# Output projections of two attention layers from high and low halves of their operands, three products of rounded type each

## The chip, the cores and the metric

The kernel runs on one core of a Trainium2 chip. The core has five engines with queues of their own: TensorE (PE in the profile, its weight loads PEld), VectorE (DVE), ScalarE (ACT), GpSimd (POOL) and SyncE (SP), which here issues most transfers. They wait for each other through semaphores. The metric is the device time of one execution in microseconds.

## The reference

32 sequences of 64 tokens with 256 channels go through two layers of three sublayers each, all with a residual. The first layer is: cross attention with 16 heads to 256 context tokens of 128 channels, with an output projection `Wo`; causal self attention with 16 heads and an output projection `w_proj`; a feed-forward network with quantised weights and activations. The second is: cross attention with a single head, causal self attention without output projection, and a mixture of 32 experts with 2 shared ones. Ahead of each sublayer stands a layer normalisation. The two output projections:

```python
O = jnp.einsum('bhqk,bkhd->bqhd', attn, V).reshape(B, xN, DIM)
return O @ Wo.T          # layer 0, cross attention, 256 x 256
...
y = y.transpose(0, 2, 1, 3).reshape(B, S, D)
return y @ w_proj + b_proj   # layer 0, self attention, 256 x 256
```

## The kernel before

The work is cut into 16 pairs of sequences, each 128 tokens, one per partition. X (128 x 16 x 256) stays on the chip. The six sublayers run one after the other, and each engine has an order written out by hand: `in_turn` strings the layers together, so that the end of one and the beginning of the next overlap.

Within a sublayer the pairs are pipelined in bodies: `body(i, ...)` does the middle part of pair i, the front part of pair i+1 (normalised input, projections) and the tail of pair i-1. `long_pipeline` has bodies -1 to 17; bodies 2 to 13 are a loop. The tail of a pair in the cross attention is: `mixed` turns the mixed values back, VectorE divides by the denominators (`normalise`, On), TensorE transposes On (`tail2`, into bank FB), ScalarE copies it to SBUF (`ot_out`, OnT, L708), TensorE multiplies it with `wo` (`tail3`, L500, two matmuls of type float32 with 256 columns), and VectorE adds the result to X (`add_x`, L598). In the cross attention TensorE's order about it is `tail2`, `turn(i, 5)`, `kproj(i+1, 1)`, `tail3`, `turn(i, 6)`, `scores(i+1, 0)`; VectorE's is `turned(i, 5)`, `ln_dve2` (h, L225), `add_x`, `turned(i-1, 6)` of the next body, `rowmax`.

In the first self attention the tail is the same, with `ot_out` at L1160, `tail3` at L987 and `add_x` at L1079. TensorE's order is `scores(i, 1)`, `vproj`, `turn(i, 0)`, `tail2`, the transposes of h, `pv(i, 0)`, `tail3`, and then the next body's `scores(i+1, 0)`. VectorE's is `add_x`, `mask(i, 0)`, `ln_dve`, `normalise`, `ln_dve2`, `mask(i, 1)`, `v_out(i+1)` (L1052, four additions).

`kproj` and `vproj` of the cross attention already work on halves: `cxh` and `cxl` are the context rounded to type float32r and the rest of it, `wkvh` and `wkvl` the same of the weights, and each product is the sum of three matmuls (L474 to L476, L485 to L487). ScalarE also sums the absolute values of the raw quantised weights in bodies of the first pairs (`weight_part`, L715).

Of the kernel before, what the change touches and what calls it, by code (L numbers as in the profile page):

```python
# [4 lines left out]
F32 = mybir.dt.float32  # L5
F32R = mybir.dt.float32r
# [5 lines left out]
P = 128  # L12
# [102 lines left out]
def build(nc, io, out):  # L115
    with ExitStack() as ctx:
# [132 lines left out]

        Vs = sb("Vs", [P, 2, HEADS // 2, 2, 2 * HD + 2])  # L250
# [51 lines left out]
def self_buffers(sb):  # L302

    HP = HEADS // 4
    return dict(
        Qs=sb("Qs25", [P, 2, HALF, P]), KT=sb("KT25", [P, 2, HALF, P]), Kbd=sb("Kbd25", [P, 2, HALF, 2, 4 * SEQ]),
        Sm=sb("Sm25", [P, 2, 8 * SEQ]), Pr=sb("Pr25", [P, 2, 8 * SEQ]), PT=sb("PT25", [P, 2, HP, P]),
        mx=sb("mx25", [P, 2, 8]), rden=sb("rden25", [P, HEADS]), On=sb("On25", [P, 2, DIM]),
        OnT=sb("OnT25", [P, 2, HALF, P]), xb=sb("xb25", [P, 2, DIM]), nst=sb("nst25", [P, 2, 6]),
        nmv=sb("nmv25", [P, 2, 2]), neps=sb("neps25", [P, 2, 1]))  # L310


def cross_heads(nc, ctx, env):
# [23 lines left out]
    OnT = sb("OnT", [P, 2, HALF, P])  # L337
# [4 lines left out]
    absw = sb("absw3", [P, 2 * INNER]); part = sb("part3", [P, 3])  # L342
# [11 lines left out]
    c_rd = sem("c_rd"); c_on = sem("c_on"); c_t2 = sem("c_t2"); c_t2e = sem("c_t2e"); c_wo = sem("c_wo")  # L354
# [4 lines left out]
    g["s_q3"] = s_q3; g["c_exp"] = c_exp; g["c_ke"] = c_ke; g["c_ve"] = c_ve; g["c_te"] = c_te; g["c_on"] = c_on  # L359
# [37 lines left out]
    def tensor(eng):  # L397
# [167 lines left out]
    def vector(eng):  # L565
# [29 lines left out]

        def add_x(t):
            eng.wait_ge(c_wo, t + 1)
            eng.tensor_tensor(X[:, t, :], ps[:, FB, 0:DIM], X[:, t, :], ALU.add).then_inc(s_xdone, 1)  # L598

        def body(i, u, front, mid, tail, late, ld):  # L600
# [28 lines left out]
            if mid:  # L629
                turned(i, 2)  # L630
                rowmax(i, 4)
                turned(i, 3)
                rowmax(i, 5)
                rowmax(i, 6)
                turned(i, 4)
                rowmax(i, 7)
                turned(i, 5)
            if further(i):
                ln_dve2(eng, 0, i + 2, u)
            elif closing(i):  # L640
                ln_dve2(eng, 1, 0, v)
# [25 lines left out]
    def scalar(eng):  # L667
# [49 lines left out]

        def body(i, u, front, mid, tail, late, ld):
# [54 lines left out]
    def gpsimd(eng):  # L773
# [3 lines left out]
        eng.memset(magic[:, :], ROUND).then_inc(q_m, 1)  # L777

# [43 lines left out]
        def body(i, u, front, mid, tail, late, ld):  # L822
# [24 lines left out]
def self_heads(nc, ctx, env, layer):  # L847
# [13 lines left out]
    bqs = g["bqs"][layer]  # L861
    wproj, bproj = g["wproj"], g["bproj"]
# [4 lines left out]
    Qs, KT, Kbd, Sm, Pr, PT, mx, rden, On, OnT, xb, nst, nmv, neps = (own[k] for k in (  # L867
        "Qs", "KT", "Kbd", "Sm", "Pr", "PT", "mx", "rden", "On", "OnT", "xb", "nst", "nmv", "neps"))
# [11 lines left out]
                "te": 2, "pv": 2, "rd": 1, "on": 1, "t2": 1, "t2e": 1, "wo": 1, "xb": 1}  # L880
# [19 lines left out]
    a_t2 = counter("t2", 1, "tensor"); a_t2e = counter("t2e", 1, "scalar"); a_wo = counter("wo", 2, "tensor")  # L900
    a_xb = counter("xb")

    def tensor(eng):
# [125 lines left out]
    def vector(eng):  # L1029
# [44 lines left out]

        def add_x(t, u):
# [20 lines left out]
        def body(i, u, front, mid, tail, late, ld):  # L1096
# [36 lines left out]
    def scalar(eng):  # L1133
# [59 lines left out]
    def gpsimd(eng):  # L1193
# [5 lines left out]
        eng.wait_ge(s_mask4, 1)  # L1199

# [1302 lines left out]
```

## Time and profile before

| | us |
|---|---|
| Median of 3 runs (lowest, highest) | 1292.93 (1290.94, 1304.84) |
| Profiled execution, its own time | 1292.72 |
| Its span, first to last instruction | 1290.9 |
| TensorE busy | 1203.8 (93%) |
| TensorE's weight loads busy | 985.2 (76%) |
| VectorE busy | 805.8 (62%) |
| ScalarE busy | 639.8 (50%) |
| GpSimd busy | 559.0 (43%) |
| Mean granted clock of TensorE | 0.985 |

Stretches in steady run: the cross attention from about 57 to 255 us, with TensorE busy for 189.06 of 197.70 us and VectorE for 159.61; the first self attention from about 285 to 398 us, with TensorE busy for 107.75 of 113.00 us and VectorE for 79.82. In both the granted clock is 1.00.

The span and what lies around it make the profiled execution's own time. A busy matmul is shown with its latency, so matmuls that follow each other closely overlap in the rows: what one costs its successors is the distance between two starts. Times in the rows are counted from the span's start.

### The profile page before, as it was taken

Reading aid. Unit: us, or ns where it says so; the run is one execution under the profiler, and the core shown is the slowest. Engines: PE = TensorE matmul, PEld = TensorE weight load, DVE = VectorE, ACT = ScalarE, POOL = GpSimd, SP = SyncE. Lnnn points to the kernel's source line nnn. Section 1 sums busy time; section 2 is a strip of 40 time slices with the busy share of each in tenths; the row PEclk is TensorE's granted clock in tenths of the full one; section 3 lists DMA queues with packets and bytes.
Section 4 is the critical chain, followed back from the end, with each engine's and each line's share of the span. In section 5 each row is a group of like instructions: output and inputs, shape, how many; then the busy total and the mean of one; then the engine's idle time right before and its main releaser. Section 6 shows DMA issues by size and latency. Waiting matters only on the chain.

```text
span 1290.9 us, 31700 instructions
## 1 busy us (share of the span) xinstructions
PE 1203.8 (93%) x10556; PEld 985.2 (76%) x10564; DVE 805.8 (62%) x1769; ACT 639.8 (50%) x1389; POOL 559.0 (43%) x833
## 2 busy tenths in 40 slices
PE   6899999979997778998998999999999999999998
PEld 5677777757774446877776888888888888888887
DVE  4688888757776885648997776444444544444444
ACT  5766666634544886545555343433433433433333
POOL 2244444467774443548886423323323233233232
PEclk9899999989999998999998999999999999999999
DMA  8200000000000000210000133332333333333332
GB/s 283 60 18 16 16 16 8 2 1 2 0 0 33 1 0 16 68 42 2 0 1 1 44 117 116 106 110 100 114 114 110 109 133 107 114 114 103 110 99 77
DMA packets 34041, 80.13 MB, mean 62 GB/s; under 512 B 4416, under 2 KB 12096, under 8 KB 33984
## 3 DMA queue, kind: packets, MB, share of 16 engines
q1 hardware_dynamic: 32800, 78.09, 18.7%
q10 hardware_dynamic: 1184, 1.31, 0.3%
q8 instruction: 32, 0.52, 0.2%
q14 instruction: 25, 0.20, 0.1%
HBM read 77.03 MB, written 2.36 MB: 62 GB/s over the span
## 4 chain that ended last, share of the span: by engine, by line
PE 78%; DVE 8%; issue 5%; POOL 4%; ACT 4%; DMA 0%; DVEq 0%; POOLq 0%; ACTq 0%; SPq 0%
PE ps L2158 10%; PE ps L2160 10%; PE ps L2159 10%; PE ps L2179 5%; PE ps L2181 5%; PE ps L2180 5%; PE ps L421 4%; PE ps L968 3%; PE ps L436 3%; PE ps L409 3%; PE ps L959 2%; POOL Sm L1204 2%; PE ps L947 2%; PE ps L938 2%; PE ps L975 2%
## 5 line engine op out<-in xcount | busy, mean ns | idle before, releaser
L2417 POOL TENSOR_TENSOR sw<-sg,wb 128x512 f32<-128x512 f32 x136 | 176.9, 1301 | 392.2 <-ACT sg L2268 354.8
L2337 DVE TENSOR_TENSOR a<-sw,ps 128x512 f32<-128x512 f32 x136 | 93.5, 687 | 231.2 <-POOL sw L2417 230.9
L2273 ACT ACTIVATE ah<-a 128x512 fp32r<-128x512 f32 x136 | 86.1, 633 | 292.9 <-DVE a L2337 266.4
L2158 PE MATMUL ps<-Hh,wh 128*128 128x512 f32 x544 | 217.4, 400 | 0.3 <-issue 0.3
L2160 PE MATMUL ps<-Hh,wl 128*128 128x512 f32 x544 | 215.8, 397 | 0.0
L2159 PE MATMUL ps<-Hl,wh 128*128 128x512 f32 x544 | 215.8, 397 | 0.0
L2179 PE MATMUL ps<-wh,ah 128*128 128x256 f32 x544 | 153.8, 283 | 0.1
L2181 PE MATMUL ps<-wh,al 128*128 128x256 f32 x544 | 152.8, 281 | 0.0
L2180 PE MATMUL ps<-wl,ah 128*128 128x256 f32 x544 | 152.2, 280 | 0.0
L2341 DVE TENSOR_TENSOR al<-a,ah 128x512 fp32r<-128x512 f32 x136 | 96.3, 708 | 61.5 <-ACT ah L2273 58.1
L674 ACT ACTIVATE Pr<-ps,mx 128x256 f32<-128x256 f32 x256 | 103.9, 479 | 61.2 <-DVE mx L575 61.2
L2160 PEld LDWEIGHTS ps<-Hh,wl 128*128 128x128 f32 x544 | 102.7, 189 | 25.4
L2159 PEld LDWEIGHTS ps<-Hl,wh 128*128 128x128 f32 x544 | 103.0, 189 | 18.9
L2158 PEld LDWEIGHTS ps<-Hh,wh 128*128 128x128 f32 x544 | 103.0, 189 | 18.8 <-issue 0.5
L581 DVE COPY PT<-ps 128x512 f32<-128x512 f32 x128 | 88.3, 690 | 31.5 <-PE ps L421 29.3
L2180 PEld LDWEIGHTS ps<-wl,ah 128*128 128x128 f32 x544 | 102.7, 189 | 5.8
L2179 PEld LDWEIGHTS ps<-wh,ah 128*128 128x128 f32 x544 | 102.1, 188 | 6.5 <-DVE al L2341 0.3
L2268 ACT ACTIVATE sg<-ps 128x512 f32<-128x512 f32 x136 | 81.1, 597 | 47.7 <-PE ps L2160 46.8
L2181 PEld LDWEIGHTS ps<-wh,al 128*128 128x128 f32 x544 | 102.2, 188 | 0.0
L421 PE MATMUL ps<-ident,Pr 128*128 128x128 f32 x512 | 80.6, 280 | 13.2 <-DVE PT L581 12.5
L575 DVE TENSOR_REDUCE mx<-ps 128x2 f32<-128x512 f32 x128 | 83.3, 683 | 15.2 <-PE ps L409 15.0
L1204 POOL TENSOR_TENSOR Sm<-Sm,mx 128x512 f32<-128x512 f32 x64 | 66.8, 1043 | 49.7 <-DVE mx L1044 49.4
(227 smaller groups left out, 2443.1 us busy)
## 6 DMA issues: line engine op xcount, KB each, us to landing
wb<-token_weights SPq DMA_DIRECT2D x64, 512.0 KB, 3.6
raw<-in_ew SPq DMA_DIRECT2D x66, 384.0 KB, 3.0
cT<-in_ctxT SPq DMA_DIRECT2D x16, 256.0 KB, 2.7
cx<-in_ctxT SPq DMA_DIRECT2D x15, 256.0 KB, 2.7
X<-in_x SPq DMA_DIRECT2D x1, 1536.0 KB, 7.5
wqkv<-in_wqkv SPq DMA_DIRECT2D x2, 768.0 KB, 5.5
raw3g<-in_wg SPq DMA_DIRECT2D x1, 1024.0 KB, 5.4
raw3u<-in_wu SPq DMA_DIRECT2D x1, 1024.0 KB, 7.6
```

Of the source, the lines that this page charges most:

```text
L421: ins = eng.transpose(ps[:, TB, (2 * b + kt) * P:(2 * b + kt + 1) * P], Pr[:, k % NP, b, kt * P:(kt + 1) * P], ident[:, :])
L674: ins = eng.activation(Pr[:, k % NP, b, :], ps[:, k % NP, b * CTX:(b + 1) * CTX], ACT.Exp, bias=mx[:, k % NP, b:b + 1])
L1204: eng.tensor_tensor(S, S, mx[:, k, :].unsqueeze(2).to_broadcast([P, 8, SEQ]), ALU.add).then_inc(a_sub, 1)
L2158: eng.matmul(ps[:, bank, :], wh[:, u, w], HhT[:, c, cols], start=(c == 0), stop=False)
L2159: eng.matmul(ps[:, bank, :], wh[:, u, w], HlT[:, c, cols], start=False, stop=False)
L2160: ins = eng.matmul(ps[:, bank, :], wl[:, u, w], HhT[:, c, cols], start=False, stop=(c == 1))
L2179: eng.matmul(block, ah[:, tt, w], wh[:, u, DN], start=first and j % 2 == 0, stop=False)
L2180: eng.matmul(block, ah[:, tt, w], wl[:, u, DN], start=False, stop=False)
L2181: ins = eng.matmul(block, al[:, tt, w], wh[:, u, DN], start=False, stop=last and j % 2 == 1)
L2337: eng.tensor_tensor(a[:, tt, :], sw[:, tt, :], ps[:, UB[tt], :], ALU.mult).then_inc(m_a, 1)
L2341: eng.tensor_tensor(al[:, tt, :], a[:, tt, :], ah[:, tt, :].bitcast(F32), ALU.subtract).then_inc(m_al, 1)
L2417: eng.tensor_tensor(sw[:, tt, :], sg[:, tt, :], wb[:, u, tt * UT:(tt + 1) * UT], ALU.mult).then_inc(m_sw, 1)
```

## The change

Both operands of the two output projections are split. ScalarE's `ot_out` now writes OnTh of type float32r. A new VectorE step `ot_low` reads the transposed values from PSUM again, subtracts OnTh and writes OnTl. The weights are split once: ScalarE copies `wo` to `woh` (`out_high`, in body 0 of the cross attention) and GpSimd writes the rest `wol` (`out_low`); for `wproj` the same is done at the opening of the self attention. `tail3` waits for `ot_low` and issues three matmuls for each half of the inner dimension in place of one. The absolute values of `weight_part` are written to the self attention's Kbd buffer and no longer to a tile of their own.

```diff
@@ tensor, cross attention
         def tail3(t, u):
-            eng.wait_ge(c_t2e, t + 1)
+            eng.wait_ge(c_t2l, t + 1)
             if known(t, 1):
-                eng.wait_ge(s_const, all_consts)
+                eng.wait_ge(c_w, 4)
             for c in range(HALF):
-                ins = eng.matmul(ps[:, FB, 0:DIM], OnT[:, u, c, :], wo[:, c, :],
-                                 start=(c == 0), stop=(c == 1))
+                eng.matmul(ps[:, FB, 0:DIM], OnTh[:, u, c, :], woh[:, c, :], start=(c == 0), stop=False)
+                eng.matmul(ps[:, FB, 0:DIM], OnTl[:, u, c, :], woh[:, c, :], start=False, stop=False)
+                ins = eng.matmul(ps[:, FB, 0:DIM], OnTh[:, u, c, :], wol[:, c, :], start=False, stop=(c == 1))
             ins.then_inc(c_wo, 1)
@@ vector, cross attention
+        def ot_low(t, u):
+            eng.wait_ge(c_t2e, t + 1)
+            reach(eng, c_wo, t - 1)
+            eng.tensor_tensor(OnTl[:, u, :, :], ps[:, FB, 0:DIM].rearrange("p (c n) -> p c n", c=HALF),
+                              OnTh[:, u, :, :].bitcast(F32), ALU.subtract).then_inc(c_t2l, 1)
...
                 turned(i, 5)
+            if tail:
+                ot_low(i - 1, v)
             if further(i):
                 ln_dve2(eng, 0, i + 2, u)
@@ scalar, cross attention
-            eng.activation(OnT[:, u, :, :], ps[:, FB, 0:DIM], ACT.Copy).then_inc(c_t2e, 1)
+            eng.activation(OnTh[:, u, :, :], ps[:, FB, 0:DIM], ACT.Copy).then_inc(c_t2e, 1)
+
+        def out_high():
+            eng.wait_ge(s_const, all_consts)
+            eng.wait_ge(c_w, 2)
+            eng.activation(woh[:, :, :], wo[:, :, :], ACT.Copy).then_inc(c_w, 1)
...
+            if front and known(i, 1):
+                out_high()
@@ gpsimd, cross attention
+        def out_low():
+            eng.wait_ge(c_w, 3)
+            eng.tensor_tensor(wol[:, :, :], wo[:, :, :], woh[:, :, :].bitcast(F32), ALU.subtract).then_inc(c_w, 1)
...
                 ln_pool(eng, 1, 0, v)
+            if front and known(i, 1):
+                out_low()
@@ tensor, self attention
         def tail3(t, u):
-            eng.wait_ge(a_t2e, given(a_t2e) + t + 1)
+            if known(t, 1):
+                eng.wait_ge(c_w, 6)
+            eng.wait_ge(a_t2l, given(a_t2l) + t + 1)
             eng.wait_ge(s_xdone, given(s_xdone) + base + t)
...
-                ins = eng.matmul(ps[:, FB, DIM:2 * DIM], OnT[:, u, c, :], wproj[:, c, :],
-                                 start=(c == 0), stop=(c == 1))
+                eng.matmul(out, OnTh[:, u, c, :], wph[:, c, :], start=(c == 0), stop=False)
+                eng.matmul(out, OnTl[:, u, c, :], wph[:, c, :], start=False, stop=False)
+                ins = eng.matmul(out, OnTh[:, u, c, :], wpl[:, c, :], start=False, stop=(c == 1))
@@ vector, self attention
             if front:
                 v_out(i + 1, v)
+            if tail and proj:
+                ot_low(i - 1, v)
@@ scalar, self attention, opening
                 eng.wait_ge(s_w1, late)
+                if proj:
+                    eng.wait_ge(c_w, 4)
+                    eng.activation(wph[:, :, :], wproj[:, :, :], ACT.Copy).then_inc(c_w, 1)
@@ gpsimd, self attention, ahead of the first body
+        if proj:
+            eng.wait_ge(c_w, 5)
+            eng.tensor_tensor(wpl[:, :, :], wproj[:, :, :], wph[:, :, :].bitcast(F32), ALU.subtract).then_inc(c_w, 1)
```

TensorE in the loop of the cross attention, before and then after (`tail3` is L500 before, L502 to L504 after; L474 to L476 before and L476 to L478 after are `kproj`, L421 and L423 the transposes `turn`):

```order
L476 MATMUL ps<-cxh,wkvl 128x512
L500 MATMUL ps<-wo,OnT 128x256 x2
L417 REGISTER_ALU
L421 MATMUL ps<-ident,Pr 128x128 x4
L366 REGISTER_ALU
L409 MATMUL ps<-KT,Qbd 128x256 x8
```

```order
L478 MATMUL ps<-cxh,wkvl 128x512
L502 MATMUL ps<-woh,OnTh 128x256
L503 MATMUL ps<-woh,OnTl 128x256
L504 MATMUL ps<-wol,OnTh 128x256
L502 MATMUL ps<-woh,OnTh 128x256
L503 MATMUL ps<-woh,OnTl 128x256
L504 MATMUL ps<-wol,OnTh 128x256
L419 REGISTER_ALU
L423 MATMUL ps<-ident,Pr 128x128 x4
```

The two matmuls have become six; what stands around them is as it was.

VectorE at the same place, before and after (`turned(i, 5)` is the COPY, then `ln_dve2` and `add_x`):

```order
L581 COPY PT<-ps 128x512
L225 TENSOR_SCALAR h<-X,lnmv,lnrs 128x256
L598 ISA
L598 TENSOR_TENSOR X<-ps,X 128x256
L366 REGISTER_ALU
```

```order
L584 COPY PT<-ps 128x512
L602 TENSOR_TENSOR OnTl<-ps,OnTh 128x256
L225 TENSOR_SCALAR h<-X,lnmv,lnrs 128x256
L607 ISA
L607 TENSOR_TENSOR X<-ps,X 128x256
L368 REGISTER_ALU
```

`ot_low` (L602) stands between the copy and `ln_dve2`.

VectorE in the loop of the first self attention, before and after (`ln_dve2`, `mask(i, 1)`, `v_out`, `add_x`):

```order
L1038 TENSOR_TENSOR Sm<-ps,causal 128x512
L1044 TENSOR_REDUCE mx<-Sm 128x8
L1048 REGISTER_ALU
L1052 TENSOR_TENSOR Vs<-ps,bv 64x8x16 x4
L1079 ISA
L1079 TENSOR_TENSOR X<-ps,xb 128x256
```

```order
L1070 TENSOR_TENSOR Sm<-ps,causal 128x512
L1076 TENSOR_REDUCE mx<-Sm 128x8
L1080 REGISTER_ALU
L1084 TENSOR_TENSOR Vs<-ps,bv 64x8x16 x4
L1110 TENSOR_TENSOR OnTl<-ps,OnTh 128x256
L1117 ISA
L1117 TENSOR_TENSOR X<-ps,xb 128x256
```

`ot_low` (L1110) has come behind the four additions of `v_out` and ahead of the next body's `add_x`.

## Rows read from the trace of the kernel before

**Rows 1.** The page's part 4: the chain that ended last, shares by engine.

```profile
PE 78%; DVE 8%; issue 5%; POOL 4%; ACT 4%; DMA 0%; DVEq 0%; POOLq 0%; ACTq 0%; SPq 0%
```

**Rows 2.** The chain, first layer's cross attention, one pair: start us, us, what.

```profile
217.81 0.86 PE ps L500 x4
...
220.82 1.27 DVE mx L575 x2
...
222.70 0.14 issue
```

**Rows 3.** The chain, first self attention, one pair.

```profile
331.10 0.60 ACT PT L1144
...
332.50 1.06 PE ps L987 x4
```

**Rows 4.** The timeline, PE, cross attention: start us, us, group [idle <-releaser].

```profile
202.44 1.02 PE L500 MATMUL ps<-wo,OnT 128*128 128x256 f32 x4
...
208.76 0.39 PE L485 MATMUL ps<-wkvh,cxh 128*128 128x256 f32 x1
...
208.99 0.28 PE L486 MATMUL ps<-wkvh,cxl 128*128 128x256 f32 x1
...
209.58 0.60 PE L421 MATMUL ps<-ident,Pr 128*128 128x128 f32 x4
...
217.65 1.03 PE L500 MATMUL ps<-wo,OnT 128*128 128x256 f32 x4
```

**Rows 5.** The timeline, DVE, cross attention.

```profile
217.17 0.69 DVE L581 COPY PT<-ps 128x512 f32<-128x512 f32 x1 [0.21 <-PE ps L421]
...
217.77 0.63 DVE L225 TENSOR_SCALAR h<-X,lnmv,lnrs 128x256 f32 x1
```

**Rows 6.** The timeline, ACT, cross attention, first pair and a later one.

```profile
24.54 0.84 ACT L674 ACTIVATE Pr<-ps,mx 128x256 f32<-128x256 f32 x2 [1.49 <-DVE mx L575]
...
216.53 0.38 ACT L708 ACTIVATE OnT<-ps 128x256 f32<-128x256 f32 x1 [0.23 <-PE ps L237]
```

**Rows 7.** The groups by line, whole span: busy us, mean ns | idle.

```profile
L598 DVE TENSOR_TENSOR X<-ps,X 128x256 f32 (+1 forms) x16 | 6.8, 424 | 9.9 <-PE ps L500 9.9
...
L781 POOL TENSOR_TENSOR cxl<-cx,cxh 128x512 fp32r<-128x512 f32 x15 | 19.1, 1276 | 0.0
```

**Rows 8.** The timeline, PE, first self attention.

```profile
324.29 1.13 PE L987 MATMUL ps<-wproj,OnT 128*128 128x256 f32 x4
...
332.43 1.13 PE L987 MATMUL ps<-wproj,OnT 128*128 128x256 f32 x4
...
333.50 0.66 PE L938 MATMUL ps<-Kbd,Qs 64*64 64x256 f32 x8
```

**Rows 9.** The timeline, DVE, first self attention.

```profile
321.51 0.71 DVE L225 TENSOR_SCALAR h<-X,lnmv,lnrs 128x256 f32 x1
...
323.47 1.24 DVE L1052 TENSOR_TENSOR Vs<-ps,bv 64x128 f32<-64x128 f32 x4
...
329.66 0.41 DVE L225 TENSOR_SCALAR h<-X,lnmv,lnrs 128x256 f32 x1
...
331.30 1.24 DVE L1052 TENSOR_TENSOR Vs<-ps,bv 64x128 f32<-64x128 f32 x4
```

**Rows 10.** The timeline, PE, end of the cross attention.

```profile
261.61 1.13 PE L500 MATMUL ps<-wo,OnT 128*128 128x256 f32 x4
...
262.65 0.63 PE L421 MATMUL ps<-ident,Pr 128*128 128x128 f32 x4
...
275.02 2.07 PE L500 MATMUL ps<-wo,OnT 128*128 128x256 f32 x4 [0.47 <-ACT OnT L708]
```

**Rows 11.** The timeline, DVE, end of the cross attention.

```profile
261.81 0.69 DVE L581 COPY PT<-ps 128x512 f32<-128x512 f32 x1 [0.22 <-PE ps L421]
```

**Rows 12.** The timeline, PE, end of the first self attention.

```profile
412.71 1.13 PE L987 MATMUL ps<-wproj,OnT 128*128 128x256 f32 x4 [0.47 <-ACT OnT L1160]
```

**Rows 13.** Two stretches of 2 us: busy by engine, then granted clock (PEclk).

```profile
270.00:272.00 2.00, 0.72 (x33) 0.56 (x34) 0.51 (x1) 0.60 (x1) 1.69 (x3) 0.87 0.00 0
```

More of the change, by code:

```diff
@@ L248, in ln_act @@
             eng.activation(hT[:, u, :, :], ps[:, bank, 0:DIM], ACT.Copy).then_inc(ln_hT, 1)
+        wproj_h = sb("wprojh", [P, 2, DIM], F32R); wproj_l = sb("wprojl", [P, 2, DIM], F32R)
         Vs = sb("Vs", [P, 2, HEADS // 2, 2, 2 * HD + 2])
@@ L308, in self_buffers @@
         mx=sb("mx25", [P, 2, 8]), rden=sb("rden25", [P, HEADS]), On=sb("On25", [P, 2, DIM]),
-        OnT=sb("OnT25", [P, 2, HALF, P]), xb=sb("xb25", [P, 2, DIM]), nst=sb("nst25", [P, 2, 6]),
+        OnTh=sb("OnTh25", [P, 2, HALF, P], F32R), OnTl=sb("OnTl25", [P, 2, HALF, P], F32R), xb=sb("xb25", [P, 2, DIM]), nst=sb("nst25", [P, 2, 6]),
         nmv=sb("nmv25", [P, 2, 2]), neps=sb("neps25", [P, 2, 1]))
@@ L336, in cross_heads @@
     On = sb("On", [P, 2, DIM])
-    OnT = sb("OnT", [P, 2, HALF, P])
+    OnTh = sb("OnTh", [P, 2, HALF, P], F32R); OnTl = sb("OnTl", [P, 2, HALF, P], F32R)
+    woh = sb("woh", [P, 2, DIM], F32R); wol = sb("wol", [P, 2, DIM], F32R)
     raw3 = [sb("raw3g", [P, 2, INNER]), sb("raw3u", [P, 2, INNER]), sb("raw3d", [P, 8, DIM])]
@@ L341, in cross_heads @@
     rounded = sb("rounded3", [P, 3, QW]); magic = sb("magic", [P, 1])
-    absw = sb("absw3", [P, 2 * INNER]); part = sb("part3", [P, 3])
+    absw = g["self"]["Kbd"][:, :, :, :, :].rearrange("p u h b k -> p (u h b k)"); part = sb("part3", [P, 3])
     wq3, wsc, wrs, ones = g["wq3"], g["wsc"], g["wrs"], g["ones"]
@@ L714, in weight_part @@
                 eng.wait_ge(q_part, n)
-            eng.activation(absw[:, :], raw3[n][:, :, :].rearrange("p c n -> p (c n)"), ACT.Abs,
+            eng.activation(absw, raw3[n][:, :, :].rearrange("p c n -> p (c n)"), ACT.Abs,
                            accum_out=part[:, n:n + 1]).then_inc(q_part, 1)
@@ L861, in self_heads @@
     bqs = g["bqs"][layer]
+    wph, wpl, c_w = g["wproj_h"], g["wproj_l"], g["c_w"]
     wproj, bproj = g["wproj"], g["bproj"]
@@ L866, in self_heads @@
     own = g["self"]
-    Qs, KT, Kbd, Sm, Pr, PT, mx, rden, On, OnT, xb, nst, nmv, neps = (own[k] for k in (
-        "Qs", "KT", "Kbd", "Sm", "Pr", "PT", "mx", "rden", "On", "OnT", "xb", "nst", "nmv", "neps"))
+    Qs, KT, Kbd, Sm, Pr, PT, mx, rden, On, OnTh, OnTl, xb, nst, nmv, neps = (own[k] for k in (
+        "Qs", "KT", "Kbd", "Sm", "Pr", "PT", "mx", "rden", "On", "OnTh", "OnTl", "xb", "nst", "nmv", "neps"))
     mask4, s_mask4 = g["mask4"], g["s_mask4"]
@@ L900, in self_heads @@
     a_t2 = counter("t2", 1, "tensor"); a_t2e = counter("t2e", 1, "scalar"); a_wo = counter("wo", 2, "tensor")
+    a_t2l = counter("t2l")
     a_xb = counter("xb")
@@ L1073, in normalise, with ot_low @@
                 ALU.mult).then_inc(a_on, 1)
+        def ot_low(t, u):
+            eng.wait_ge(a_t2e, given(a_t2e) + t + 1)
+            eng.wait_ge(a_wo, given(a_wo) + t - 1)
+            eng.tensor_tensor(OnTl[:, u, :, :], ps[:, FB, 0:DIM].rearrange("p (c n) -> p c n", c=HALF),
+                              OnTh[:, u, :, :].bitcast(F32), ALU.subtract).then_inc(a_t2l, 1)
         def add_x(t, u):
@@ L1159, in ot_out @@
             eng.wait_ge(a_wo, given(a_wo) + t - 1)
-            eng.activation(OnT[:, u, :, :], ps[:, FB, 0:DIM], ACT.Copy).then_inc(a_t2e, 1)
+            eng.activation(OnTh[:, u, :, :], ps[:, FB, 0:DIM], ACT.Copy).then_inc(a_t2e, 1)
         def body(i, u, front, mid, tail, late, ld):
```

7 lines of the change are left out of this document (4 added, 3 removed).

## The prediction

> **What bounds the kernel now.** I read the page first: its part 4 puts 78% of the chain that ended last on TensorE and 8% on VectorE [rows 1]. So a TensorE microsecond is normally worth a microsecond. The change touches one step only, the output projection of a pair of sequences (`tail3`), in two of the six stages, so I read those two from the inside: first the chain of waits for one pair of each stage, then the timelines of the engines around `tail3`.
>
> In the cross attention one pair takes 15.2 us, from one `tail3` at 202.44 to the next at 217.65 [rows 4]. `tail3` (L500) stands in the chain with its full 0.86 us; later in the pair the chain leaves TensorE for the row maxima on VectorE, 1.27 us, and comes back through a hand-over of 0.14 us [rows 2]. That VectorE piece begins only when TensorE's scores are there, and the scores stand behind `tail3`. Whatever delays `tail3` delays everything. In the first self attention one pair takes 8.1 us, from 324.29 to 332.43 [rows 8]; `tail3` (L987) is again in the chain with 1.06 us, and the only break per pair is ScalarE's PT copy, 0.60 us, ahead of it [rows 3]. Neither stage has a wait behind `tail3` that began earlier and could swallow a delay. I look for three things: what the six rounded matmuls cost against the two full ones; when the new VectorE step can end; and when TensorE wants its result.
>
> **The matmuls.** The kernel already does this kind of product: six rounded 128x256 matmuls of `vproj`. They start at 208.76, the second follows 0.23 us later, and what comes behind them starts at 209.58: 0.82 us for six, 0.23 for the first and about 0.12 for each other [rows 4]. The two full ones take 0.86 us in the cross attention [rows 2] and 333.50 - 332.43 = 1.07 us in the self attention, where they pay for their first weight load too [rows 8]. With the wait that is now in front, the first weight load can't be done ahead, so I take 0.82 in both. Gain: 0.04 us a pair in the cross attention, 0.25 in the self attention. The Trainium skill (FP8 and Floating Point Precision, TensorE Precision Notes) says that a true FP32 product takes four passes through the array and a reduced one a single pass; three products would then cost three quarters, a gain of some 0.21 us on each `tail3` as an estimate from that page. The trace agrees only in part: the spacing of 0.12 is that of one pass, but the first matmul's load takes most of the gain away.
>
> **The wait in the cross attention.** `tail3` must now wait for `ot_low` on VectorE, which stands behind the copy `turned(i, 5)`. Before, it waited only for ScalarE's OnT copy, done at 216.91 [rows 6]. `turned` starts at 217.17 and the next VectorE step at 217.77 [rows 5], so `ot_low` can't start before 217.77. It reads 128x256 from PSUM and as much from SBUF and writes SBUF, the shape of the residual add L598: 0.42 us [rows 7]. Its end is 218.19. The hand-over to TensorE is between nothing and the 0.14 of [rows 2]; I take 0.10. `tail3` starts at 218.29 and not at 217.65: 0.64 us later (0.54 to 0.68). Less 0.04 that is 0.60 a pair (0.50 to 0.64). Behind the waiting `tail3` TensorE has `turn(i, 6)` and the next scores, and for these wait VectorE (the residual add, PT, the maxima) and through them ScalarE's exponentials. All shift together. Pairs in steady run: the bodies 2 to 14, 13 of them; body 1 is held up by ScalarE's sums over the raw weights and I cost it at nothing. 13 x 0.60 = **7.8 us** (6.5 to 8.3).
>
> The body of the last pair has no `kproj` between `turn(i, 5)` and `tail3`, so TensorE comes earlier: at 261.61, and goes on at 262.65 [rows 10]. VectorE starts the copy at 261.81 [rows 11]; 0.60 until the next, 0.42 and 0.10 give 262.93, 1.32 late; six matmuls take 0.22 less than the 1.04. **1.1 us** (1.0 to 1.2).
>
> **The wait in the self attention.** Here `ot_low` is last in VectorE's body, behind the four additions of `v_out`. VectorE's piece from the end of `pv` on has one length in one body and another in the next, since the normalisation L225 takes 0.71 in one and 0.41 in the other. In the first kind `v_out` starts at 323.47 and takes 1.24 [rows 9]; with 0.42 and 0.10 `tail3` can start at 325.23, against 324.29 [rows 8]: 0.94 late. In the second kind 331.30 + 1.24 + 0.42 + 0.10 = 333.06 against 332.43: 0.63 late. Mean 0.78, less the gain of 0.25: 0.53 a pair. Bodies 1 to 14 lie on the chain: 14 x 0.53 = **7.5 us**. Bounds: all of the second kind with no hand-over, 0.28 (3.9 us); all of the first with 0.14, 0.73 (10.2 us). The last body has no `v_out`, and I cost it at nothing.
>
> **The two last pairs.** In each stage pair 15 is finished alone, with every step in line: the extra step costs 0.42 and two hand-overs, some 0.55. Against this stand shorter matmuls. In the cross attention L500 ran 2.07 there [rows 10], at the lower of the clock's two levels (the stretch before has a mean granted clock of 0.87, [rows 13]); six rounded ones would take some 1.6, twice the 0.82. That about cancels: +0.1. In the self attention 1.13 [rows 12] becomes about 0.9: +0.3. Together **0.4 us** (-0.4 to 1.0).
>
> **The weights, once.** Two ScalarE copies and two GpSimd subtractions of 128x512 are added, and the self attention's GpSimd queue now holds its first normalisation behind one. A subtraction of this size took 1.28 [rows 7]; the copy is bounded by two exponentials, 0.84. ScalarE's first copy falls in front of an idle time of 1.49 us in pair 0 [rows 6]; GpSimd holds no step of pair 0 behind its own; the second couple falls where TensorE is already 1.1 late. Taken at nothing; without that cover up to 2 x 0.84 + 2 x 1.28 = 4.2 us. The absolute sums of the raw weights move to another tile and keep their size and place: nothing.
>
> **Sum.** 7.8 + 1.1 + 7.5 + 0.4 = 16.8 us on the profiled execution's 1292.72, which is the median of the runs (1292.93): **1309.5 us**, 1.3% slower. The bounds add up to 11.0 and 24.8: 1303.7 to 1317.5.
>
> **Rivals.** 1. *Only one stage pays.* In one stage TensorE's delay falls into a wait that another engine would have caused anyway, and only about half of the sum is left: 1292.7 + 8 to 9 = 1301.5. For it: the chain of the cross attention does leave TensorE for VectorE once a pair. Against: that piece starts with the scores, which are behind `tail3`. 13%.
>
> 2. *The wait isn't there, only the cheaper matmuls are.* Place: `tail3` in both stages. It decides if VectorE's piece ends before TensorE comes, which needs it 0.63 to 0.94 us shorter than [rows 9] has it, 0.64 in [rows 5]. Then each pair gains: 13 x 0.04 + 14 x 0.25 = 4.0, giving 1289, not slower. The page's three quarters with no first load to pay would give 27 x 0.21 = 5.7 us by its figures, about 1287. Against it stands the plain order on VectorE. 5%.
>
> 3. *More than the sum.* `ot_low` is stretched as L225 is, by 0.30 us (0.71 against 0.41, [rows 9]), while GpSimd works: 27 x 0.30 = 8.1, 1317.6; or the added waits around the end of the cross attention let the clock fall earlier than in the stretch of [rows 13], and some 5 us of TensorE's work run at half speed, 1314. Against the first: L598 and its like read PSUM too and keep to 0.42. 10%.
>
> The forecast keeps 72%. The change does what it says; the instructions added are all there in the order.
>
> **Numbers.** A run of this kernel can tell about 1%, 12.9 us, from no change. Above 1305.9 lie nearly all of the forecast (0.70) and rival 3 (0.10); within 1% lie rival 1, most of rival 2 and the low end of the forecast, 0.18; faster by over 1% would need more than the page's rule gives: 0.02. The range runs from 1300 to 1318: the bounds of the forecast, most of rivals 1 and 3.
>
> **What would show it.** In the profile after: idle time of TensorE in front of L502 and in front of the self attention's six, 0.5 to 0.9 us each, released by VectorE's OnTl; the pair's period at 15.8 us in the cross attention (15.2 now) and 8.7 in the self attention (8.1 now); the six matmuls at 0.8 us. The stages behind the first self attention keep their length. I am wrong if the period of a stage stays (rival 1), if no such idle time is shown (rival 2), or if `ot_low` has a mean well over 0.42 us or the clock is lower in a stretch where it was full (rival 3).

## The result and the profile after

| | before | after |
|---|---|---|
| Median in us (lowest, highest; runs) | 1292.03 (four runs on the same chip) | 1311.85 (1310.06, 1313.83; 4) |
| Profiled execution, its own time | 1292.72 | 1313.83 |
| Its span | 1290.9 | 1311.8 |
| TensorE busy | 1203.8 | 1207.8 |
| VectorE busy | 805.8 | 815.2 |
| Mean granted clock | 0.985 | 0.981 |

The ratio is 1.0141, 95% interval 1.0114 to 1.0169 (the two medians alone give 1.0153): the change costs about 1.4%. TensorE is busy for only 4 us more of the 20.9 us of span. The rest is waiting.

The waits of TensorE in the steady stretches, first 57 to 262 us (cross attention), then 295 to 400 us (self attention). Columns: engine, tile and line, what was waited for; total us, times, longest us. The last row is the kernel before, 57 to 255 us.

```profile
PE ps L423 <- DVE PT L584: 8.5, 14, 1.5
PE ps L502 <- DVE OnTl L602: 5.5, 13, 0.4
...
PE ps L1018 <- DVE OnTl L1110: 8.3, 11, 0.9
PE ps L987 <- ACT PT L1184: 3.8, 11, 0.3
...
PE ps L421 <- DVE PT L581: 8.5, 14, 1.5
```

The second and third row are new, each a wait for `ot_low`. The first, for VectorE's PT, is as long in the kernel before, 8.5 us. The fourth, for ScalarE's PT, stands in the chain before too [rows 3].

The timeline of TensorE in the cross attention (start us, us, group, idle before it and its releaser):

```profile
206.94 0.38 PE L502 MATMUL ps<-woh,OnTh 128*128 128x256 f32 x1 [0.42 <-DVE OnTl L602]
...
222.71 0.38 PE L502 MATMUL ps<-woh,OnTh 128*128 128x256 f32 x1 [0.42 <-DVE OnTl L602]
222.93 0.28 PE L503 MATMUL ps<-woh,OnTl 128*128 128x256 f32 x1
...
223.40 0.28 PE L504 MATMUL ps<-wol,OnTh 128*128 128x256 f32 x1
223.52 0.60 PE L423 MATMUL ps<-ident,Pr 128*128 128x128 f32 x4
```

and of VectorE beside it:

```profile
221.63 0.69 DVE L584 COPY PT<-ps 128x512 f32<-128x512 f32 x1 [0.22 <-PE ps L423]
222.24 0.41 DVE L602 TENSOR_TENSOR OnTl<-ps,OnTh 128x256 fp32r<-128x256 f32 x1
222.57 0.40 DVE L225 TENSOR_SCALAR h<-X,lnmv,lnrs 128x256 f32 x1
```

A pair takes 222.71 - 206.94 = 15.77 us, against 15.21 in [rows 4]. `ot_low` ends at 222.65 and `tail3` starts 0.06 later. From the start of VectorE's copy to `tail3` there are 1.08 us; before there were 217.65 - 217.17 = 0.48 [rows 4, 5]. So `tail3` is 0.60 late. From the first of the six matmuls to what follows them it is 222.71 to 223.52, 0.81 against 0.86. That leaves +0.55 a pair.

The chain of waits shows the same piece, one pair earlier, from the other side (start us, us, what). VectorE's new step is now a link:

```profile
206.01 0.47 issue
206.47 0.42 DVE OnTl L602
...
206.94 0.38 PE ps L502
```

The self attention, TensorE and then VectorE:

```profile
335.42 0.38 PE L1018 MATMUL ps<-wprojh,OnTh 128*128 128x256 f32 x1 [0.92 <-DVE OnTl L1110]
...
336.11 0.28 PE L1020 MATMUL ps<-wprojl,OnTh 128*128 128x256 f32 x1
336.32 0.66 PE L966 MATMUL ps<-Kbd,Qs 64*64 64x256 f32 x8
...
344.09 0.38 PE L1018 MATMUL ps<-wprojh,OnTh 128*128 128x256 f32 x1 [0.61 <-DVE OnTl L1110]
```

```profile
333.60 1.24 DVE L1084 TENSOR_TENSOR Vs<-ps,bv 64x128 f32<-64x128 f32 x4
334.86 0.42 DVE L1110 TENSOR_TENSOR OnTl<-ps,OnTh 128x256 fp32r<-128x256 f32 x1
```

From the start of `v_out` to `tail3` there are now 1.82 us. Before there were 324.29 - 323.47 = 0.82 in one body and 332.43 - 331.30 = 1.13 in the next [rows 8, 9]. `tail3` is 1.00 and 0.69 late. The six take 336.32 - 335.42 = 0.90, not 0.81: the last of them is followed 0.21 later by the scores, which work on 64 x 64 tiles, where in the cross attention transposes follow after 0.12.

Where the 20.9 us of span went, from the starts of `tail3` in the timelines (us; "again" and "third" are the two repeats told of below):

| Stretch | before | after | after again | after third |
|---|---|---|---|---|
| up to pair 1's `tail3` | 65.43 | 65.09 | 65.04 | 65.16 |
| 12 steady pairs, cross attention | 182.57 | 189.04 | 189.11 | 189.12 |
| its last two pairs | 27.02 | 28.83 | 28.86 | 29.55 |
| to the self attention's first | 16.69 | 17.18 | 17.90 | 17.23 |
| 13 pairs, self attention | 105.88 | 114.17 | 114.25 | 114.26 |
| to pair 14's, in body 15 | 7.13 | 7.70 | 7.10 | 7.10 |
| last pair | 7.99 | 10.76 | 10.69 | 8.46 |
| all that follows | 878.19 | 879.03 | 878.25 | 876.32 |
| span | 1290.9 | 1311.8 | 1311.2 | 1307.2 |

Two rows hold 14.8 of the 20.9: the steady pairs of the two stages. They are the same to 0.1 us in each profile of after, and a second profile of before has 182.70 and 105.88. Most of the others differ from one execution to the next by more than that. The last pair shows why; stretches of 3 us, busy time by engine, then the granted clock, after:

```profile
417.00:420.00 3.00, 1.96 (x28) 1.50 (x29) 2.19 (x7) 0.73 (x2) 1.74 (x3) 0.91 0.00 0
420.00:423.00 3.00, 2.65 (x24) 2.21 (x23) 2.59 (x10) 1.50 (x3) 1.53 (x3) 0.50 0.00 0
423.00:426.00 3.00, 2.28 (x9) 1.12 (x8) 1.69 (x7) 1.78 (x3) 1.46 (x5) 0.50 0.00 0
```

Here TensorE had the lower level of its clock (0.50, 1.2 GHz of 2.4) for some 9 us, at the change of stage.

### The profile page after: what moved, and what is told of

The parts are those of the page before. It is cut to its first block, busy times and chain, and to the rows that moved or that the text cites. A ratio compares the mean times of both kernels' runs of the same rounds, so it can differ in the third digit from the quotient of the medians.

```text
span 1311.8 us, 31905 instructions
## 1 busy us (share of the span) xinstructions
PE 1207.8 (92%) x10628; PEld 988.1 (75%) x10628; DVE 815.2 (62%) x1801; ACT 641.2 (49%) x1391; POOL 562.0 (43%) x835
## 4 chain that ended last, share of the span: by engine, by line
PE 74%; DVE 10%; issue 7%; ACT 4%; POOL 4%; DVEq 0%; DMA 0%; ACTq 0%; POOLq 0%; SPq 0%
PE ps L2204 10%; PE ps L2206 10%; PE ps L2205 10%; PE ps L2225 5%; PE ps L2227 5%; PE ps L2226 5%; PE ps L423 4%; PE ps L996 3%; PE ps L438 3%; PE ps L411 3%; POOL Sm L1250 2%; DVE mx L578 1%; PE ps L975 1%; POOL Kbd L1257 1%; PE ps L987 1%
## 5 line engine op out<-in xcount | busy, mean ns | idle before, releaser
L423 PE MATMUL ps<-ident,Pr 128*128 128x128 f32 x512 | 79.7, 278 | 14.5 <-DVE PT L584 13.8
L578 DVE TENSOR_REDUCE mx<-ps 128x2 f32<-128x512 f32 x128 | 83.3, 683 | 15.2 <-PE ps L411 15.1
```

Source lines behind the costliest of these rows:

```text
L423: ins = eng.transpose(ps[:, TB, (2 * b + kt) * P:(2 * b + kt + 1) * P], Pr[:, k % NP, b, kt * P:(kt + 1) * P], ident[:, :])
L578: eng.tensor_reduce(mx[:, k % NP, :], ps[:, k % NP, :].rearrange("p (a n) -> p a n", a=2), AX.X, ALU.max, negate=True).then_inc(c_max, 1)
```

## The experiments

Steady pairs, in us each, from the starts of `tail3` (the self attention has two kinds of body that alternate). The ratio is to the kernel before on the same chip; runs is the number of executions:

| Kernel | cross | self | runs | ratio (95%) |
|---|---|---|---|---|
| before | 15.21 | 8.145 | | |
| after | 15.75 | 8.98 / 8.67 | 4 | 1.0141 (1.0114, 1.0169) |
| e1_cross_only | 15.76 | 8.145 | 4 | 1.0080 (1.0050, 1.0111) |
| e2_self_only | 15.22 | 9.00 / 8.68 | 4 | 1.0073 (1.0050, 1.0096) |
| e3_wait_only | 15.91 | 9.15 / 8.83 | 4 | 1.0192 (1.0145, 1.0238) |
| e4_matmuls_only | 15.07 | 7.99 | 10 | 0.9978 (0.9953, 1.0002) |
| e5_moved | 15.08 | 8.11 | 12 | 0.9984 (0.9965, 1.0004) |
| e8_behind_scores | 15.08 | 7.85 / 8.21 | 12 | 0.9992 (0.9981, 1.0002) |

**One stage at a time.** In `e1_cross_only` the self attention is as before, in `e2_self_only` the cross attention:

```diff
 e1_cross_only, self attention
-            eng.wait_ge(a_t2l, given(a_t2l) + t + 1)
+            eng.wait_ge(a_t2e, given(a_t2e) + t + 1)
...
-                ins = eng.matmul(out, OnTh[:, u, c, :], wpl[:, c, :], start=False, stop=(c == 1))
+                ins = eng.matmul(ps[:, FB, DIM:2 * DIM], OnTh[:, u, c, :], wproj[:, c, :],
+                                 start=(c == 0), stop=(c == 1))
...
-            if tail and proj:
-                ot_low(i - 1, v)
```

> Only the cross attention's output projection is changed; the first self attention's is as before. If each stage pays its own wait, the cross attention's period stays at 15.77 us (15.22 before), the self attention's goes back to 8.14, and the total is 0.55 x 12 for the steady pairs plus 1.2 and 0.6 for the last two, about 8 us over the kernel before: 1300. If only the self attention paid (rival 1), it is within 2 us of before. If the granted clock is what costs, the mean granted clock is under 0.985 and the periods of the steady pairs explain only part of the difference.

> Only the first self attention's output projection is changed. If each stage pays its own wait, the self attention's bodies take 8.98 and 8.67 us by turns (8.14 before), the cross attention's 15.22, and the total is 0.64 x 13 plus 0.6 and 0.5 for the last pairs, about 9.4 us over before: 1301.5; together with the cross attention alone this must give the whole. With a lower granted clock where this sublayer ends, up to 3 us more.

Measured: 1304.03 us (1300.01 to 1305.59) and 1302.22 (1301.75 to 1302.81), against 1293.29 for the kernel before on that chip. The changed stage has the period of after, the other that of before, to 0.02 us. Over their steady pairs the two cost 6.5 and 8.6 us, 15.1 together, where after has 14.8: the stages pay each for itself, and their costs add. The spans, +11.0 and +9.2, come to 20.2 of the 20.9, but there the sum is in part chance: `e1_cross_only` was expected at 1300, and 3.4 of its 11.0 us lie in the last two pairs of the self attention, which it hasn't changed (8.00 and 10.54 us for 7.13 and 7.99, with the granted clock at 0.77 and then 0.50 from 408 to 417 us). The theory that only one stage pays is out.

**The wait and the matmuls apart.** `e3_wait_only` keeps `ot_low` and its wait, with the two full matmuls; `e4_matmuls_only` has the six rounded ones and no `ot_low`. It leaves out the low half of the attention's output and multiplies the high half by the weights' high half twice, so that the number of matmuls is that of after:

```diff
 e3_wait_only, self attention (the cross attention likewise)
-                eng.matmul(out, OnTh[:, u, c, :], wph[:, c, :], start=(c == 0), stop=False)
-                eng.matmul(out, OnTl[:, u, c, :], wph[:, c, :], start=False, stop=False)
-                ins = eng.matmul(out, OnTh[:, u, c, :], wpl[:, c, :], start=False, stop=(c == 1))
+                ins = eng.matmul(ps[:, FB, DIM:2 * DIM], OnTh[:, u, c, :], wproj[:, c, :],
+                                 start=(c == 0), stop=(c == 1))
```

```diff
 e4_matmuls_only, cross attention (the self attention likewise)
-            eng.wait_ge(c_t2l, t + 1)
+            eng.wait_ge(c_t2e, t + 1)
...
-                eng.matmul(ps[:, FB, 0:DIM], OnTl[:, u, c, :], woh[:, c, :], start=False, stop=False)
+                eng.matmul(ps[:, FB, 0:DIM], OnTh[:, u, c, :], woh[:, c, :], start=False, stop=False)
...
-                ot_low(i - 1, v)
```

> The step on VectorE and the wait for it are there, but ScalarE's copy, both operands and the two matmuls are of full float32 as before (the low half is then zero and is not used; the weights are not split). If the wait is what costs and the rounded matmuls give a little back, this is slower than the changed kernel: about 0.59 a pair in the cross attention (period 15.81) and 0.83 in the self attention (mean period 8.97), 8 + 1.9 + 12 = about 22 us over before, 1314. If six rounded matmuls cost TensorE more than two full ones, this one is faster than the changed kernel, near 1305.

> The six rounded matmuls are there, the step on VectorE and the wait for it are not: the low half of the attention's output isn't computed, and its product takes the high half once more. If the wait is the whole loss, this is faster than the kernel before: in the cross attention the first weight load can again be done ahead, six matmuls take 0.71 instead of 0.86, 0.15 a pair; in the self attention 0.90 instead of 1.06, 0.16 a pair: 13 x 0.15 + 14 x 0.16 = 4 us, 1288. If the rounded matmuls themselves cost, it is slower than before. By the page's rule of three quarters it would be 5.7 us faster.

Measured: 1314.37 us (1313.12 to 1324.38) and 1289.02 (1287.80 to 1297.80). In the cross attention the wait alone costs 15.91 - 15.21 = 0.70 a pair and the matmuls alone bring 15.21 - 15.07 = 0.14; the difference, 0.56, is what after pays. In the self attention it is 8.99 - 8.145 = 0.84 in the mean and 0.15; 0.69, against the 0.68 of after. The whole of `e4_matmuls_only` can't be told from before (0.9953 to 1.0002); its pairs can. In the cross attention, with nothing to wait for, the first of the six has its weights loaded ahead. The timeline of TensorE in `e4_matmuls_only`, cross attention:

```profile
216.22 0.28 PE L502 MATMUL ps<-woh,OnTh 128*128 128x256 f32 x1
216.33 0.28 PE L503 MATMUL ps<-woh,OnTh 128*128 128x256 f32 x1
...
216.81 0.28 PE L504 MATMUL ps<-wol,OnTh 128*128 128x256 f32 x1
```

The weight loads are on record too: the first of the six in after, then in `e4_matmuls_only`, cross attention and self attention.

```profile
222.71 0.19 PEld L502 LDWEIGHTS ps<-woh,OnTh 128*128 128x128 f32 x1 [0.85 <-DVE OnTl L602]
...
215.99 0.19 PEld L502 LDWEIGHTS ps<-woh,OnTh 128*128 128x128 f32 x1
...
321.30 0.19 PEld L1016 LDWEIGHTS ps<-wprojh,OnTh 128*128 128x128 f32 x1
```

In the cross attention of `e4_matmuls_only` the load starts 0.23 ahead of its matmul, at 215.99, and the second matmul follows the first by 0.11. In after the load can start only when the wait ends, at 222.71, and the second follows by 0.22: there the new wait costs the lateness and another 0.1 us of weight load. Without the wait the six take 0.71, the two full ones 0.86. In the self attention this part is missing: without any wait the load starts with its matmul too, at 321.30, behind `pv`, which works on 128 x 64 tiles, and the second follows by 0.22 (321.30 and 321.52). So there the wait costs its lateness alone.

**The wait taken away by order.** In `e5_moved` the same step stands earlier on VectorE, in `e7_moved_cross` only that of the cross attention:

```diff
 e5_moved, vector, cross attention
                 rowmax(i, 7)
+                if tail:
+                    ot_low(i - 1, v)
                 turned(i, 5)
-            if tail:
+            elif tail:
                 ot_low(i - 1, v)
 e5_moved, vector, self attention
+            if tail and proj:
+                ot_low(i - 1, v)
             if front:
                 v_out(i + 1, v)
-            if tail and proj:
-                ot_low(i - 1, v)
```

> The changed kernel whole, with only the place of the new VectorE step moved: in the cross attention ahead of the copy turned(i, 5), in the first self attention ahead of v_out. If the loss is the place of the step in VectorE's order, nearly all of it goes and the gain of the matmuls stays: period 15.08 us in the cross attention (15.22 before, 15.77 changed), and in the self attention 8.14 - 0.15 plus a wait of at most 0.1 = 8.0 to 8.1 (8.14 before, 8.82 changed): 1289 to 1291, 2 to 4 us under the kernel before. If the step costs wherever it stands (VectorE as such being short of time), it stays above 1300.

> The step moved in the cross attention only. Period 15.08 there, 8.98 and 8.67 by turns in the self attention as in the changed kernel: about 13 x 0.69 + 1 = 10 us under the changed kernel, 1301.

Measured: 1292.39 us (1290.20 to 1293.83) against 1292.56 for before on that chip and, in a single run, 1298.48. The instructions are those of after, and the 20 us are gone. `e7_moved_cross` has 15.08 in the cross attention and keeps 8.99 / 8.68 in the self attention. TensorE of `e5_moved`, cross attention, then self attention:

```profile
230.39 0.39 PE L478 MATMUL ps<-cxh,wkvl 128*128 128x512 f32 x1
230.62 0.28 PE L502 MATMUL ps<-woh,OnTh 128*128 128x256 f32 x1
...
319.91 0.66 PE L989 MATMUL ps<-Vs,PT 128*64 128x34 f32 x16 [0.34 <-ACT PT L1186]
320.62 0.38 PE L1020 MATMUL ps<-wprojh,OnTh 128*128 128x256 f32 x1
```

```profile
229.91 0.42 DVE L602 TENSOR_TENSOR OnTl<-ps,OnTh 128x256 fp32r<-128x256 f32 x1
...
320.07 0.42 DVE L1112 TENSOR_TENSOR OnTl<-ps,OnTh 128x256 fp32r<-128x256 f32 x1 [0.32 <-ACT OnTh L1202]
```

In the cross attention `ot_low` ends at 230.33, ahead of TensorE, and the period is that of `e4_matmuls_only` (15.08 and 15.07): the whole subtraction is free. In the self attention 0.12 of wait is left (8.11 against 7.99): `ot_low` now waits for ScalarE's OnTh and ends at 320.49, `tail3` starts 0.13 behind it, and `pv` and `tail3` stand 0.71 apart in place of 0.59. Against the kernel before the total is no difference that can be told (0.9965 to 1.0004): some 2 us under it were expected, and the steady pairs of the profile are 2.15 us shorter together, but its last pair took 10.11 us, at a mean granted clock of 0.79 (401.00 to 410.80), where before has 7.99.

**The step doubled.** In `e6_double_step` VectorE does the subtraction twice, the first time into a tile that nobody reads:

```diff
+            eng.tensor_tensor(spare[:, :].rearrange("p (c n) -> p c n", c=HALF), ps[:, FB, 0:DIM].rearrange("p (c n) -> p c n", c=HALF),
+                              OnTh[:, u, :, :].bitcast(F32), ALU.subtract)
             eng.tensor_tensor(OnTl[:, u, :, :], ps[:, FB, 0:DIM].rearrange("p (c n) -> p c n", c=HALF),
```

> The changed kernel with the new VectorE step done twice, the first time into a spare tile. If the delay of the matmuls is the end of that step, each pair grows by the step's own distance of 0.34 to 0.44 us once more, in both stages: periods 16.15 and 9.2, 27 x 0.38 = 10 us over the changed kernel, 1320 to 1325. If an idle time of TensorE that was there anyway bounds the pair, the periods stay at 15.77 and 8.82.

Measured in a single run: 1326.92. Expected were 1320 to 1325. The cross attention's pair takes 16.10, 0.34 more than after. On VectorE the two steps start at 209.49 and 209.82, 0.33 apart, so the delay goes about one for one into the time. The self attention has 9.32 and 9.01, again 0.34 more, in seven of 13 intervals, and 8.62 in the last (8.27 after); the other five take 10.76 to 10.91. There the clock had fallen. Stretches of 8 us in `e6_double_step`, the third number from the end being the granted clock:

```profile
304.00:312.00 8.00, 6.77 (x71) 5.52 (x67) 3.97 (x11) 2.74 (x8) 4.49 (x8) 0.79 0.01 4
312.00:320.00 8.00, 6.41 (x56) 4.74 (x49) 5.66 (x14) 2.25 (x7) 3.81 (x6) 0.81 0.01 3
320.00:328.00 8.00, 6.48 (x74) 5.46 (x72) 5.15 (x14) 4.03 (x10) 5.68 (x9) 0.98 0.00 0
328.00:336.00 8.00, 6.96 (x82) 5.41 (x81) 6.31 (x16) 4.03 (x10) 4.83 (x9) 1.00 0.00 0
```

Each of the five pairs is 1.4 to 1.9 us longer. The waits in front of `tail3` are 0.95 and 1.26 us in turn here, and the other eight intervals had them at the full clock. In after, with 0.92 and 0.61, the clock held through these pairs in all three profiles. That the longer waits brought the falls about is likely but not shown: this is one execution. It is the clock's part of rival 3, seen in steady pairs in this kernel only.

**`tail3` behind the scores.** `e8_behind_scores` is `e5_moved`, and in the self attention `tail3` and `add_x` stand in the next body, behind the first scores and the first mask:

```diff
 tensor, self attention
             if mid:
                 scores(i, u, 0)
+            if late and proj:
+                tail3(i - 2, u)
...
-            if tail and proj:
-                tail3(i - 1, v)
```

> The version e5_moved (the subtraction ahead of turned(i, 5) in the cross attention and ahead of v_out in the first self attention), and in the self attention tail3 and add_x of a pair stand in the next body, behind the first scores on TensorE and behind the first mask on VectorE. In e5_moved the self attention keeps 8.11 us a pair where the six matmuls alone (e4_matmuls_only) give 7.99: pv starts at 319.91 and tail3 at 320.62, 0.71 later instead of 0.59, since the subtraction ends at 320.49 behind ScalarE's OnTh. Theory A (what is left is this last wait of 0.12): with the scores' 0.59 us ahead of tail3 the wait is gone, the pair takes 7.99, the whole some 14 x 0.12 = 1.7 us less than e5_moved, 1288 to 1291. Theory B (the six take 0.90 and not 0.82 because the row-tiled scores follow them): now transposes follow, the start after the last of the six comes 0.12 later and not 0.21, and a further 0.09 a pair goes, down to 7.90, unless the scores lose the same behind pv. Rival C (the pair isn't bound by TensorE there but by the round over the mask, the exponential and PT): no gain over e5_moved, 8.11 a pair, and the idle time ahead of pv, 0.34 now, grows by what tail3 no longer waits. A measurement of the whole can't tell 1.7 us from nothing; the pair's period in the trace decides.

Measured: 1292.08 us (1290.95 to 1293.85), no difference from before; expected were 1288 to 1291. The pairs decide, and they are of two kinds. TensorE in the one and in the other:

```profile
322.07 0.66 PE L989 MATMUL ps<-Vs,PT 128*64 128x34 f32 x16 [0.34 <-ACT PT L1188]
323.03 0.66 PE L968 MATMUL ps<-Kbd,Qs 64*64 64x256 f32 x8 [0.30 <-issue]
...
330.28 0.66 PE L989 MATMUL ps<-Vs,PT 128*64 128x34 f32 x16 [0.34 <-ACT PT L1188]
330.87 0.66 PE L968 MATMUL ps<-Kbd,Qs 64*64 64x256 f32 x8
331.47 0.39 PE L1018 MATMUL ps<-wprojh,OnTh 128*128 128x256 f32 x1
...
332.16 0.29 PE L1020 MATMUL ps<-wprojl,OnTh 128*128 128x256 f32 x1
332.29 0.60 PE L977 MATMUL ps<-ident,Pr 128*128 128x128 f32 x4
```

The undisturbed kind takes 7.85, so rival C, no gain, is out. Theory A's 0.12 is gone, and theory B's further 0.09 as well: transposes now follow 0.13 after the last of the six, and the eight scores lose nothing. The other 0.05 under the expected 7.90 lies in the four transposes, which now follow the six and not the 64 x 64 scores: they take 0.43 from their start to the next group's (332.29 to 332.72), in `e5_moved` 0.49 (322.12 to 322.61). The Trainium skill (TensorEngine Tiling, Key Properties) says that a change of the tiling mode drains the engine. The new order has one such change less a pair (128 x 64 for `pv` and 64 x 64 for the scores are now neighbours), and the trace agrees, with 0.21 us in front of the 64 x 64 scores against 0.13 in front of transposes. The other kind has a new idle time that no semaphore explains:

```profile
PE ps L968 <- issue: 1.7, 5, 0.5
```

Five times, at every second pair. Bodies 2 to 13 are a loop of two bodies, six times round, so it turns back five times, and it does so exactly there, between `pv` and the scores. In `e5_moved` six matmuls of `tail3`, 0.9 us, stand ahead of that point and cover it; with only `pv` ahead it costs 0.3 to 0.5. The twelfth interval would be the next of this kind, but there the loop ends and doesn't turn back: it takes 7.85. That the turn of the loop is the cause is inferred from the place and the count; a loop of four bodies, which would tell, wasn't run, nor does a row show the idle time covered in `e5_moved`.

**The clock at the end of the self attention.** Two repeats of after and one of before, unchanged:

> The changed kernel once more, without an edit. In its first profile the self attention's last pair took 10.76 us where TensorE's granted clock had fallen to 0.5, and e1_cross_only, with an unchanged self attention, 10.54; e2_self_only and e3_wait_only took 8.47. Theory A: that fall is not the change's; from one execution to the next it is there or not. Then at least one of the repeats takes about 8.5 in that pair with the granted clock at 1.00, and the time is some 2.3 us less by it, all else being equal. Rival B: the longer waits of both stages bring it about each time; then each repeat takes about 10.7. The steady pairs take 15.76 and 8.98 or 8.67 in either case.

> The changed kernel a third time, without an edit, as e9_after_again. Theory A: about 8.5 us or 10.7 us in the self attention's last pair, not the same in all three profiles. Rival B: 10.7 us in all three.

> The kernel before once more, without an edit. In its first profile the self attention's last pair took 7.99 us at the full clock, and the clock had fallen at the beginning, between 48 and 57 us. Theory A (the fall at a change of stage comes and goes): the place of the falls isn't the same again, and the sum of the steady pairs is: 15.21 us and 8.145 us each. Rival B (the place belongs to the kernel): the same places again, 7.99 in the last pair.

Measured: 1313.18, 1309.18 and 1292.79. The last pair took 10.69, 8.46 and 8.00. The stretch that has 0.50 in the first profile of after, in `e9_after_again` and then in `e11_after_third`:

```profile
423.00:426.00 3.00, 1.90 (x9) 1.21 (x9) 1.62 (x7) 2.12 (x3) 1.49 (x4) 0.50 0.00 0
...
423.00:426.00 3.00, 1.56 (x10) 0.90 (x10) 1.63 (x7) 2.20 (x3) 1.64 (x5) 1.00 0.00 0
```

The same kernel has the fall there in two executions and not in the third, worth 2.2 to 2.3 us. So the change doesn't bring it about each time. `e1_cross_only` (10.54) and `e5_moved` (10.11) had it, `e2_self_only` and `e3_wait_only` (8.47) hadn't, and before hadn't in two profiles. For before, theory A missed and rival B came: the falls were again at 48 to 57 us and 270 to 278 us. None of the three profiles of after has the one at 48 to 57 us. The Trainium skill (TensorE: Matmul & The Clock Gate, What's actually happening) says that one and the same kernel has more or fewer slow matmuls at its start from one run to another; these profiles show the like at a change of stage in mid kernel.

Every execution, with or without a profile, has a mean granted clock on record. Of the six of after, three had 0.984 to 0.986 and took 1309.2 to 1310.3 us, three had 0.981 to 0.983 and took 1313.2 to 1313.8. Of 47 of the kernel before, on three chips, 32 had 0.983 or more and took 1291.1 to 1293.8 us; 15 had 0.982 or less and took 1294.4 to 1303.6. So falls that come and go belong to both kernels, and at the higher clock the two still lie 15 us or more apart: the clock isn't what the change costs.

## Why the prediction was right, and where it was off

The forecast was 1309.5 us for the profiled execution, 16.8 us over before; measured were 1313.83, 1313.18 and 1309.18, and a median of 1311.85. The case forecast is the one that came, by the mechanism that was named: `tail3` waits in both stages for a step that stands too late on VectorE. By its steps:

- **Cross attention, steady pairs, 0.60 each:** measured 0.55, and 0.54 over 12 intervals, 6.5 us for them. The lateness was 0.60 for 0.64, since the hand-over took 0.06 and not 0.10. The six took 0.81 to 0.82 as said. The thirteenth pair's share lies ahead of 65 us, where before had a fall of the clock and after hadn't: net -0.3. That fall, gone in each profile of after, the sum had not foreseen.
- **Its body 15, 1.1:** measured +1.2, with TensorE idle for 1.11 us in front of `tail3` (in the third profile +2.4, where the clock had fallen at 261 us).
- **Its last pair, +0.1 (-0.4 to 1.0 for both last pairs):** measured +0.6, and 0.5 more up to the self attention's first `tail3`, which the sum had only as one of its 14 pairs. The six took 1.58 at the lower clock, as said (1.6).
- **Self attention, 0.53 a pair:** this is the term that was mis-sized. Measured 0.83 and 0.52, mean 0.68, and 8.3 us over 13 intervals where 6.9 had been worked out. Two parts: the gain of the matmuls was 0.17 and not 0.25, because the six cost 0.90 in front of the scores; a term taken from `vproj`, which has transposes behind it, didn't carry over. And `tail3` was 1.00 and 0.69 late for 0.94 and 0.63: `ot_low` starts 0.02 after `v_out` has ended, and the hand-over takes 0.14.
- **Its last pair, +0.3:** +0.5 at the full clock, and 2.8 in the profiled execution, 2.3 of it the fall of the clock that comes and goes. The bounds, up to 1.0, had left this out.
- **Weights, nothing:** no cost is seen. `e4_matmuls_only` has both couples and no wait; it reaches pair 1's `tail3` at 65.44 us (before 65.43), and from the cross attention's last `tail3` to the self attention's first it takes 16.61 (before 16.69). On ScalarE in pair 0 the copy takes idle time, of which 0.97 us is left where [rows 6] had 1.49:

```profile
22.95 0.62 ACT L725 ACTIVATE woh<-wo 128x512 fp32r<-128x512 f32 x1
24.54 0.84 ACT L685 ACTIVATE Pr<-ps,mx 128x256 f32<-128x256 f32 x2 [0.97 <-DVE mx L578]
```

Of the rivals, the first (one stage pays) fell with `e1_cross_only` and `e2_self_only`. The second (no wait) fell with the waits themselves; its price is what `e4_matmuls_only` shows, 1289.02 for a forecast of 1289. The Trainium skill (FP8 and Floating Point Precision, TensorE Precision Notes) gives four passes for a true FP32 product, from which the prediction estimated a gain of 0.21 us a pair; measured were 0.14 to 0.15. From start to start a rounded matmul takes 0.12 here and a full one 0.43, which bears out one pass against four. The third, that `ot_low` is stretched, fell: its means are 0.41 and 0.42 us,

```profile
L1110 DVE TENSOR_TENSOR OnTl<-ps,OnTh 128x256 fp32r<-128x256 f32 x16 | 6.8, 424 | 1.5 <-ACT OnTh L1200 0.9
L602 DVE TENSOR_TENSOR OnTl<-ps,OnTh 128x256 fp32r<-128x256 f32 x16 | 6.6, 414 | 1.2 <-ACT OnTh L719 1.2
```

and its other half, the clock, did occur, though at the end of the self attention and not in every execution. That the total came so close is partly luck. The terms missed in opposite directions: the cross attention's 13 pairs with what lies ahead of them brought 6.1 us for 7.8, its end 1.8 for 1.2, the self attention up to pair 13 8.8 for 7.5, its last pair 0.5 at the full clock for 0.3. These measured terms make 17.2, for 16.8; the remaining 3.7 us of the first profile are the falls of the clock at the self attention's end and what all that follows varies by. The forecast lay 2.35 us under the median. The upper bounds as listed add up to 24.9, not 24.8, which changes nothing.

What stays open: how much of the falls of the clock at the changes of stage the longer waits bring about. The means of the unprofiled executions show that there are falls, not where, and three profiles of after and two of before don't settle how often this one comes.

## What to carry to other kernels

A step that the limiting engine needs costs by the moment at which it ends, and its place in the queue sets most of that: here 0.42 us of VectorE a pair was worth 20 us in all behind a copy or four additions, and nothing that could be measured one place earlier. Once the wait is there, the step's length counts as well, about one for one in `e6_double_step`. Before adding such a step, list what stands ahead of it on its engine and compare its end with the moment the consumer asks. And cost a group of matmuls with its neighbours: whether its first weight load can be done ahead (0.1 us) and which tiling follows (0.09 us) weighed here about as much as the change from full to rounded matmuls (0.15 us).

## What the runs showed of the hardware

- In the cross attention the wait in front of the six matmuls also exposed the first weight load: 0.22 us to the second matmul instead of 0.11. Behind matmuls of another tiling (128 x 64 in front of 128 x 128) it was 0.22 without a wait too.
- A 128 x 128 matmul followed by a 64 x 64 tiled one: 0.21 us from start to start; followed by transposes 0.12 to 0.13.
- A return of the loop on TensorE with little queued ahead goes with 0.3 to 0.5 us of idle time (inferred, as said).
- With waits of 0.92 and 0.61 us in turn the clock stayed at its upper level through the self attention's steady pairs in three profiles; in the one profile with waits of 0.95 and 1.26 us five of 13 intervals were 1.4 to 1.9 us longer, at a mean granted clock of 0.79 to 0.81 in two stretches of 8 us.
- The mean granted clock of one and the same kernel differed between executions, 0.974 to 0.985 in 47 of the kernel before, and the time with it, 1291.1 to 1303.6 us.
- The hand-over from VectorE's subtraction to TensorE took 0.06 us in the cross attention and 0.13 to 0.14 in the self attention.
